# A mixture-of-experts layer pair around attention: other units for turning, routing and turning out, and the routed rows loaded into other tiles

### What does this kernel compute?

```python
x = x + 0.5 * ffn(layernorm(x))
x = x + attention(layernorm(x))          # 16 heads of 8, causal, ternary weights
x = x + 0.5 * ffn(layernorm(x))

def ffn(x):
    xf = x.reshape(4096, 128)
    xn = xf * rsqrt(mean(xf * xf) + eps)
    probs = softmax(xn @ router_w.T)                      # 8 experts
    topk_p, topk_i = top_k(probs, 2)
    rw = topk_p / sum(topk_p)
    dispatch = the first 640 tokens of each expert        # capacity 1.25 * 4096 / 8
    eout = (silu(xf[dispatch] @ rg) * (xf[dispatch] @ ru)) @ rd
    routed = zeros.at[dispatch].add(eout * weight * valid)
    shared = silu(x @ sg) * (x @ su) @ sd
    return shared + routed
```

### What does the change do?

Chunks 1 to 3 are turned at units 1, 3 and 5 and chunks 4 to 7 at units 14, 16, 18 and 20, with their other jobs set by that unit. Routing begins at units 9 and 24 and is one step shorter. Results of the chunks and of the experts are turned out at other units. The routed rows of all eight chunks are loaded into the tile of normed rows, which the scatter has sent by then, and the stores stand behind all loads. In the second layer the opening takes the first chunk through before the second and third group's roots.

```diff
-PREP = (None, 0, 3, 6, 10, 14, 18, 22)
-TURN = [base(False, i) + (10 if i < 3 else 8) for i in range(CHUNKS)]
-ROUTE = (14, 30)
+TURN_X = (None, 1, 3, 5, 14, 16, 18, 20)
+TURN_D = (9, 22, 25, 33, 41, 53, 61, UNITS)
+ROUTE = (9, 24)
+def turn_rows_at(e):
+    return base(True, e) - 6
+def turn_out_at(e):
+    return base(True, e) + (13 if e + 2 < NE else 9)
 # jobs of TensorE
-        put(PREP[c] + 2, "turn_x", c)
-        put(PREP[c] + 5, "logits", c)
+        put(TURN_X[c], "turn_x", c)
+        put(TURN_X[c] + 1, "logits", c)
-        put(ROUTE[h] + 5, "counts", h)
+        put(ROUTE[h] + 3, "counts", h)
-        put(TURN[i], "turn_result", i)
+        put(TURN_D[i], "turn_result", i)
-        put(base(True, e) + 8, "turn_out", e)
+        put(turn_out_at(e), "turn_out", e)
 # jobs of ScalarE
-        put(PREP[c] + 3, "high_x", c)
+        put(TURN_X[c] + 2, "high_x", c)
-        put(base(False, i) + 8, "keep", base(False, i) + 7)
+        put(min(base(False, i) + 9, UNITS), "keep", base(False, i) + 7)
-        put(b - 5, "high_rows", e)
+        put(turn_rows_at(e) + 2, "high_rows", e)
-        put(b + 8, "keep", b + 7)
+        put(b + 9, "keep", b + 7)
 # jobs of VectorE
-            put(PREP[c] + half, "norm", c, half)
-        put(PREP[c] + 4, "low_x", c)
-        put(PREP[c] + 7, "logits", c)
+            put(max(TURN_X[c] - 2 + half, 0), "norm", c, half)
+        put(TURN_X[c] + 2, "low_x", c)
+        put(TURN_X[c] + 4, "logits", c)
-        for n in range(7):
-            put(ROUTE[h] + (0, 2, 3, 4, 5, 6, 7)[n], "route", h, n)
+        for n in range(6):
+            put(ROUTE[h] + (0, 2, 3, 4, 5, 6)[n], "route", h, n)
-        put(TURN[i] + 1, "receive", i)
+        put(min(TURN_D[i] + 2, UNITS + 1), "receive", i)
-        put(b + 9, "receive_rows", e)
+        put(turn_out_at(e) + 2, "receive_rows", e)
 # the routed rows at the layer's end
-                acc = [z[:].rearrange("p s d -> p (s d)")[:, 0:512] for z in xgn]
+                acc = xn[:, :, 0:DIM]
-                            if c >= 2:
-                                sp.wait_ge(S["routed_added"], C0 + c - 1)
...
-                            sp.dma_start(acc[c % 2].rearrange("p (t d) -> p t d", d=DIM), acc_v[:, TPB * c:TPB * (c + 1), :])\
-                              .then_inc(s_acc[c % 2], 16)
+                            sp.dma_start(acc[:, TPB * c:TPB * (c + 1), :], acc_v[:, TPB * c:TPB * (c + 1), :]).then_inc(s_acc[c], 16)
+                        sp.wait_ge(S["gathered"], 16 * ST * NE * (f + 1))
                         for c in range(CHUNKS):
                             routed(c)
-                            if f == 1 and c >= 1:
-                                store(c - 1)
                         if f == 1:
-                            store(CHUNKS - 1)
+                            for c in range(CHUNKS):
+                                store(c)
 # VectorE at the start of the second layer
-                            for g in range(3):
-                                join(g)
+                            join(0)
                             norm(0, 0)
                             norm(0, 1)
+                            join(1)
+                            low_x(0)
+                            join(2)
                             for g in range(3):
                                 square(g)
-                            low_x(0)
```

More of the change, by code:

```diff
@@ L141, in jobs_of_pe @@
     for i in range(CHUNKS):
-        put(TURN[i], "turn_result", i)
+        put(TURN_D[i], "turn_result", i)
     for e in range(NE):
-        put(base(True, e) - 6, "turn_rows", e)
-        put(base(True, e) + 8, "turn_out", e)
+        put(turn_rows_at(e), "turn_rows", e)
+        put(turn_out_at(e), "turn_out", e)
     return at
@@ L156, in jobs_of_act @@
     if f == 0:
-        put(TERNARY + 6, "keep_weights")
+        put(TERNARY + 7, "keep_weights")
     for i in range(CHUNKS):
-        put(base(False, i) + 8, "keep", base(False, i) + 7)
+        put(min(base(False, i) + 9, UNITS), "keep", base(False, i) + 7)
     for e in range(NE):
@@ L183, in jobs_of_dve @@
         put(8, "join", 2)
-        put(10, "square", 2)
+        put(11, "square", 2)
         for n in range(5):
@@ L187, in jobs_of_dve @@
     for h in range(2):
-        for n in range(7):
-            put(ROUTE[h] + (0, 2, 3, 4, 5, 6, 7)[n], "route", h, n)
+        for n in range(6):
+            put(ROUTE[h] + (0, 2, 3, 4, 5, 6)[n], "route", h, n)
     for i in range(CHUNKS):
-        put(TURN[i] + 1, "receive", i)
+        put(min(TURN_D[i] + 2, UNITS + 1), "receive", i)
     for e in range(NE):
         b = base(True, e)
-        put(b + 9, "receive_rows", e)
+        put(turn_out_at(e) + 2, "receive_rows", e)
         for j in range(2):
             put(b - 6 + j, "low_weights", e, j)
-        put(b - 4, "low_rows", e)
+        put(turn_rows_at(e) + 2, "low_rows", e)
     return at
@@ L290, in build @@
         s_xgl = [sem(f"expert_rows_loaded_{u}") for u in range(2)]
-        s_acc = [sem(f"routed_loaded_{u}") for u in range(2)]
+        s_acc = [sem(f"routed_loaded_{c}") for c in range(CHUNKS)]
         s_out = sem("out_stored")
@@ L666, in route @@
                                                                    op0=ALU.mult, op1=ALU.mult))
+                                mine.wait()
                             elif step == 4:
-                                mine.wait()
-                            elif step == 5:
                                 dve.wait_ge(S["counted"], 2 * f + h + 1)
@@ L752, in finish @@
                         def finish(c):
-                            dve.wait_ge(s_acc[c % 2], 16 * (f * (CHUNKS // 2) + c // 2 + 1))
+                            dve.wait_ge(s_acc[c], 16 * (f + 1))
                             dve.wait_ge(S["x_added"], C0 + c + 1)
-                            xc = x[:, TPB * c:TPB * (c + 1), :].rearrange("p t d -> p (t d)")
-                            dve.tensor_tensor(xc, xc, acc[c % 2], ALU.add).then_inc(S["routed_added"], 1)
+                            xc = x[:, TPB * c:TPB * (c + 1), :]
+                            dve.tensor_tensor(xc, xc, acc[:, TPB * c:TPB * (c + 1), :], ALU.add).then_inc(S["routed_added"], 1)
                             if f == 0:
```

### Where does the old version spend its time?

One profiled execution on the slowest core, in us unless ns is written; L12 is line 12 of the kernel. 1 busy time (PEld: TensorE's weight loads), 2 busy tenths in 40 slices (PEclk: granted clock), 3 DMA queues, 4 the chain that ended last, 5 costly groups with the idle time before them and its releaser, 6 DMA issues. The chain is left out here.

```text
span 1102.2 us, 17763 instructions
## 1 busy us (share of the span) xinstructions
PE 921.2 (84%) x6503; PEld 657.8 (60%) x6503; DVE 705.2 (64%) x1544; ACT 557.3 (51%) x875; POOL 406.8 (37%) x363
## 2 busy tenths in 40 slices
PE   4999966999913769999899999999599997599991
PEld 3777755888802435555455555555377875588881
DVE  5886853554576887778778777671368774345543
ACT  3456433444412447867676776657255554244440
POOL 2207771456512105161524430000500677235551
PEclk9999987999965689999999999999699999799996
DMA  9601102454230000000000000000100110145426
GB/s 335 262 1 45 50 7 57 99 107 77 25 81 0 1 1 1 2 2 2 3 2 2 1 2 1 2 2 2 57 1 1 40 51 9 57 97 108 76 25 159
DMA packets 61432, 51.13 MB, mean 46 GB/s; under 512 B 6565, under 2 KB 53253, under 8 KB 61088
## 3 DMA queue, kind: packets, MB, share of 16 engines
q1 hardware_dynamic: 44256, 37.70, 10.7%
q0 software_dynamic: 15616, 10.69, 6.9%
q10 hardware_dynamic: 1472, 1.58, 0.4%
HBM read 31.79 MB, written 26.64 MB: 53 GB/s over the span
## 5 line engine op out<-in xcount | busy, mean ns | idle before, releaser
L712 DVE TENSOR_TENSOR h<-ps,silu 128x512 f32<-128x512 f32 (+1 forms) x256 | 150.5, 588 | 205.4 <-ACT silu L524 204.0
L1309 DVE TENSOR_REDUCE a_negm<-ps 128x1 bf16<-128x384 f32 (+3 forms) x352 | 217.8, 641 | 66.4 <-PE ps L1403 63.9
L524 ACT ACTIVATE silu<-ps 128x512 f32<-128x512 f32 (+1 forms) x256 | 131.9, 521 | 148.3 <-PE ps L886 148.0
L1216 ACT ACTIVATE a_pm<-ps 128x1024 f32<-128x1024 f32 x160 | 164.1, 1028 | 76.9 <-PE ps L1424 75.1
L493 POOL DMA_INDIRECT acc_scratch<-eon,token x80 | 126.1, 1576 | 145.1 <-DVE eon L731 125.6
L483 POOL DMA_INDIRECT xg_scratch<-xn,sidx x128 | 131.5, 1027 | 128.4 <-DVE sidx L682 90.6
L1401 PE MATMUL ps<-a_kt,a_qt 128*128 128x384 bf16 (+3 forms) x512 | 138.2, 312 | 17.6 <-DVE a_negm L1309 15.7
L1422 PE MATMUL ps<-a_qt,a_kt 128*128 128x384 bf16 (+3 forms) x512 | 116.4, 302 | 8.3 <-DMA a_qt<-a_nmt 4.4
L1401 PEld LDWEIGHTS ps<-a_kt,a_qt 128*128 128x128 bf16 x512 | 51.2, 100 | 95.4 <-DVE a_negm L1309 65.1
L1403 PE MATMUL ps<-mask_qk,ident_b 128*128 128x128 bf16 x512 | 101.0, 226 | 0.0
L886 PE MATMUL ps<-xgthi,whi 128*128 128x320 f32 x256 | 97.0, 379 | 3.2 <-DVE h L712 3.2
(11 more groups left out here) (207 smaller groups left out, 1814.1 us busy)
## 6 DMA issues: line engine op xcount, KB each, us to landing
xg_scratch<-empty SPq DMA_DIRECT2D x16, 330.0 KB, 7.1
xgn<-xg_scratch SPq DMA_DIRECT2D x16, 330.0 KB, 4.5
acc_scratch<-zeros SPq DMA_DIRECT2D x16, 320.0 KB, 7.4
wgu<-rg SPq DMA_DIRECT2D x16, 256.0 KB, 3.2
wgu<-ru SPq DMA_DIRECT2D x16, 256.0 KB, 4.4
wd<-rd SPq DMA_DIRECT2D x16, 256.0 KB, 2.9
xgn<-acc_scratch SPq DMA_DIRECT2D x16, 256.0 KB, 3.0
x<-x_in SPq DMA_DIRECT2D x8, 256.0 KB, 6.5
```

The lines of the kernel that those rows point to most:

```text
L524: act.activation(s_[:, n % 2, 0:w], ps[:, 2 * (n % 2), 0:w], ACT.Silu).then_inc(S["silu_made"], 1)
L712: dve.tensor_tensor(h_[:, r, 0:u.width], ps[:, 2 * (n % 2) + 1, 0:u.width], s_[:, n % 2, 0:u.width], ALU.mult)\
L1216: act.activation(pm[j % 2][:, c, :], ps[:, bank:bank + 2, :].rearrange("p b c -> p (b c)"), ACT.Exp, scale=SC).then_inc(A["exp_made"], 1)
L1309: dve.tensor_reduce(negm[:, t, h:h + w], src, AX, ALU.max, negate=True).then_inc(A["m_reduced"], 1)
```

### How long did it take before?

| what | value |
|---|---|
| median of three runs (lowest to highest) | 1103.59 us (1103.11 to 1105.57) |
| the profiled execution: its own time, its span | 1104.01 us, 1102.2 us |
| TensorE, VectorE, ScalarE, GpSimd busy | 84%, 64%, 51%, 37% |
| TensorE from 930 to 948 us: busy, granted clock | 0.00 of 18 us, 0.61 |
| TensorE from 140 to 190 us: busy, granted clock | 32.13 of 50 us, 0.80 |
| second layer, expert 5 and expert 6: first gather starts at | 1041.46 us, 1054.68 us |
| 1081 to 1102 us: TensorE busy, mean DMA rate | 0.00 us, 200 GB/s |

### What was expected?

The prediction took GpSimd's scatter to bound TensorE's wait for the first routed rows in each layer. Holes -37 us, later gathers +9 us, loads at the layers' ends -8 us gave -36 us: 1068 us, range 1058 to 1081 us.

### Faster or slower?

The edit saved 3.6% of the run time.

The kernel with the change takes 1062.75 us (median of 4 runs, 1062.42 to 1066.02) against 1103.35 us before beside it; the ratio is 0.9635, with a 95% interval of 0.9612 to 0.9658. In a later set of five runs it took 1063.92 us against 1104.99 us. The profiled execution has a span of 1060.6 us, against 1102.2 us before.

The account below looks back on a forecast made before the run.

Parts of the forecast that it names:

- the main cause: Before the first routed rows in each layer: GpSimd's scatter bounds TensorE's wait; starting it earlier was estimated to gain 37 us.
- TensorE's two holes: TensorE's waits at the turn of the first routed rows, 17.5 and 19.5 us; 16 and nearly all 19.5 us would go.
- 14 to 17 us for routing that ends six units earlier: Shared units before the scatter: moving from unit 21 to 15 saves six units, each 2.1 us, or 2.4 to 2.9 us.
- The way to the other side: First units: three packed chunks make VectorE pace TensorE, slots hardly earlier, later gathers leave about 1108 us; slower 0.03.
- The step that was too large: The two holes before the first routed rows: 16 us and nearly 19.5 us, plus clock gains, estimated at 37 us.
- 2 us for the granted clock: At the two holes: TensorE's granted clock would not fall there, a further 1 us each.
- the step that let the scatter end earlier by as much as it starts earlier: GpSimd's scatter in each layer: it ends earlier by as much as the first half's slots come earlier.
- the forecast's scatter without a gap: GpSimd's 64 indirect copies, some 1.28 us apart, run without a gap; second half's slots arrive before the first half is through.
- The loss at the end: End of both layers: gathers of experts 5, 6 and 7 queue on GpSimd, last starts some 4.5 us later, +9 us.
- The loads: Layers' ends: routed rows come at once, about 15 us instead of 21.4, -6 us; first layer -2 us; together -8.
- The second layer's opening: Second layer's start: first chunk's low part no longer waits for all three roots (6.17 us), gaining some 2 us more.

### Why the change gained 41 us and the forecast said 36

The forecast was 1068 us, in a range of 1058 to 1081 us, and 1062.75 us came. The direction and the main cause were right; two terms of the sum were wrong, one too large by 7 us and one of 12.6 us missing, and partly cancelled. That the total came within 6 us is in part luck.

**The main cause: the scatter starts earlier, and TensorE's two holes close.** In each layer 64 scatter copies on GpSimd stand between the routing and the first expert, some 1.28 us apart, and TensorE waited 17.5 and 19.5 us for them. The change lets the first copy start at 69.70 us instead of 84.73 us, and in the second layer 55.7 us behind the first root of its norms (GpSimd's first step there) instead of 73.7 us. The waits fell to 5.7 and 4.9 us, and the first routed rows are turned 12.1 and 17.2 us earlier, 29.3 of the 41.6 us between the two spans. With only the units at which the chunks are turned and routed put back, the kernel took 1087.29 us instead of 1063.92 us, with the two waits at 36.5 us in all; with nothing new but those units, the order of the chunks' jobs and the second layer's opening it took 1074.89 us, against 1104.99 us before. The forecast's 14 to 17 us for routing that ends six units earlier came out as 15.0 us in the first layer, 4.1 us of it from the shorter routing and the looser order of a chunk's jobs.

**The way to the other side did not come.** Packing three chunks into the first units was to make VectorE the pace and keep the slots late. VectorE did stretch single units there, to as much as 4.65 us from one unit's first matmul to the next's (2.2 to 3.6 us before, ahead of the first slots of the first layer, where the forecast had 2.4 to 2.9 us), but the slots, which are the targets that routing computes for the scatter, came 15.0 and 18.0 us earlier.

**The step that was too large: the holes.** The forecast took 16 + 19.5 us and 2 us for the granted clock, 37.5 us, and rounded to 37 us; the holes gave 29.3 us. Of the 6.2 us between 35.5 and 29.3 us, 2.5 us are the first copies, which came 15.0 and 18.0 us earlier, and 3.7 us the step that let the scatter end earlier by as much as it starts earlier: it grew. From the first copy to the turned rows it took 92.1 us in the first layer, 89.2 us before, so the 15.0 us became 12.1 us, and 90.3 us in the second, 89.5 us before. In another profiled execution of the kernel after, the second half's slots came late in the second layer, and the scatter stood 2.42 us for them; so the forecast's scatter without a gap no longer held there. Of the clock's 2 us some 0.7 us came. From the start of the turn to the third matmul of the second unit behind it the first layer needed 4.93 us instead of 5.79 us, and the second 4.51 us instead of 4.38 us. Behind a wait of 4.85 us the turn still took 1.30 us at a granted clock of 0.50 (1.2 GHz), and the next unit's six matmuls 2.20 us, where they take 1.40 us at 2.4 GHz.

**The step that was missing: an expert takes 12.43 us instead of 13.22 us.** The forecast had no term for the experts' own pace, though the change moved a job there: ScalarE takes the high part of an expert's rows one unit later. Before, ScalarE reached those rows one unit too early, stood 2.23 us with the silus behind it, and TensorE waited for the product of those. Over 16 experts 0.79 us are 12.6 us. With that one table entry put back the kernel took 1071.91 us instead of 1063.92 us, at 13.06 us an expert; with that entry alone changed the kernel before took 1095.43 us instead of 1104.90 us, at 12.60 us. The 0.17 us that are left come from turning the experts' results out later: with that put back alone the pace was 12.60 us too. It was in the trace of before: the line of that cast has 73.9 us of ScalarE's idle time in front of it, some 31 us of them outside the two holes (about 22.5 and 20.5 us).

**The loss at the end was seen rightly.** An expert's gather, five indirect copies, adds its result to a scratch in memory. Results turned out five units later make the gathers queue on GpSimd at the end: the last two of the second layer waited 2.45 and 2.39 us for the landing of the one before. The forecast put 9 us on it. With the turn-out put back the kernel took 1058.00 us, 5.9 us less than 1063.92 us. That is net of the 0.17 us per expert that the old place costs, 2.7 us over 16, so by that count the queue costs some 8.6 us, an estimate. The traces agree: from the first turned rows to the last gather's landing, or in the first layer to the first add of the sums, the change gained 1.6 and 2.4 us, 4.0 us in all, and 12.6 less 8.6 is 4.0.

**The loads were sized rightly.** 8 us were forecast for loading all sums of the routed rows at once; with the loads through two buffers and the stores between them put back the kernel took 1071.45 us, 7.5 us more.

**The second layer's opening**, in which the first chunk no longer waits for all three roots, was put at 2 us; with the old one the kernel took 1066.94 us, 3.0 us more, with intervals that barely overlap.

Put back one at a time, the parts sum to 23.4 + 3.0 + 8.0 + 7.5 - 5.9 = 36.0 us of the 41.1 us between before (1104.99 us) and after (1063.92 us). The other 5.1 us no run puts back. The likeliest part of it is the shorter routing and the looser order inside a chunk's jobs: in the run with the old units, which kept them, the first routed rows were still turned 2.8 and 4.8 us earlier than before, and 3.0 us of that are the opening's. A kernel with the old turn-out, and the first expert's rows turned a unit later, took 1053.69 us.

### What carries over to other kernels?

Where every engine follows a fixed list, look for the job that an engine reaches before its input is there: the idle time in front of that job's line, on whatever engine, shows that work behind it may be held, though not what that costs. Here 31 us of such idle time were worth 9.5 us, so change the one entry and measure. When a producer with a fixed pace bounds a stretch, count from its first start, and spend what wait is left by moving the consumer behind work that is ready. Delaying a result is free only until its next user, here GpSimd at some 11.4 us an expert, falls behind at the end.

### What did the runs show of the hardware?

**The scatter copies lengthen beside VectorE.** The same 128 copies took 3.9 us more after the change (the costliest groups of before and after):

```profile
L483 POOL DMA_INDIRECT xg_scratch<-xn,sidx x128 | 131.5, 1027 | 128.4 <-DVE sidx L682 90.6
```

```profile
L484 POOL DMA_INDIRECT xg_scratch<-xn,sidx x128 | 135.4, 1058 | 91.2 <-DVE sidx L682 53.4
```

Most take 0.97 us and some up to 1.50 us. From 930 us on in the kernel before, where VectorE had nothing to do, all took 0.97 us; every copy over 1.05 us, 25 before and 39 after, ran at least partly beside a VectorE instruction. So did most of the copies that took 0.97 or 0.98 us, 67 of 98 and 85 of 88, so VectorE's being busy is not enough. The Trainium skill says in Advanced Engine Details and Errata, VectorE Performance Modes, that VectorE's second SBUF port is shared with GpSimd, and that GpSimd's instructions and VectorE's two-port ones block each other. The trace agrees as far as the long copies lie beside VectorE's work; no run here isolates the port.

**A short wait can leave the clock up.** With the first expert's rows turned a unit later, the turn of five blocks took 0.74 us behind a wait of 1.51 us, at a granted clock of 1.00 (2.4 GHz), and 1.30 us behind one of 2.96 us, at 0.50 (1.2 GHz), as it did behind 19.5 us. With the old turn-out besides, it took 0.74 us at 1.00 behind a wait of 3.05 us (timeline of TensorE):

```profile
910.20 0.74 PE L925 MATMUL ps<-cst,xgn 128*128 128x128 f32 x5 [3.05 <-DMA xgn<-xg_scratch]
```

So near 3 us the length of the wait does not decide it by itself.
